# A vision block with top-k attention and routed experts: first images in two shifted copies, first norm on VectorE, and the last steps in another order with other PSUM banks and rows stored by image

### Which function is being tuned?

```python
patches = img.reshape(64, 3, 14, 14, 14, 14).transpose(0, 2, 4, 1, 3, 5).reshape(64, 196, 588)
h = concat([cls_tok, token, patches @ W.T + b]) + ...pos       # 64 x 198 x 128
xn = layernorm(h)
Q, K, V = 8 heads of 16 from xn
attn = Q @ K.T / 4
topv, top_idx = top_k(attn, 26)                                # of 198 keys, per query
h = h + (softmax over the kept keys, zero elsewhere) @ V @ Wo.T + bo
xn2 = layernorm(h)
affinity = softmax(xn2 @ gate_weight).T                        # 16 experts
gating, index = top_k(affinity, 24)                            # each expert takes 24 of 198 tokens
x_e = gelu(xn2[index] @ w1 + b1) @ w2 + b2
out = h + scatter_add(index, gating * x_e)
```

### Which lines change?

The first group's strips are loaded in two shifted copies instead of three: six transfers an image instead of nine, seven matmuls of 84 partitions for a patch row instead of five of 126. Weights for both layouts are turned at the start. The first group's norm runs on VectorE, around the folding of the biases; all other groups' norms stay on GpSimd. In the steps after the last tile the orders of TensorE, ScalarE and VectorE are changed, the last two groups use other PSUM banks for the gather and the experts, and the last group's gathered tokens lie in another buffer. The last group's output rows are finished, copied and stored image by image. The helpers `centre` and `refine` move out of the GpSimd block and take the engine as an argument. The hidden layer and the rows of the experts take the group as an argument; those hunks only pass it on and are left out here.

```diff
     CP = C * P
     QS = -(-P // SH)
+    SH0 = 2
+    QS0 = P // SH0
...
+        tokWT0 = PT[0][0:SH0 * CP, 0, 0, :, :].rearrange("p h l -> p (h l)")[:, 0:QS0 * D] \
+            .rearrange("p (q d) -> p q d", q=QS0)
         setup_room = PT[1][:, 0, :, :, :].rearrange("p c h l -> p (c h l)")
...
+        XG_LAST = PT[0][:, 0, 0, :, :].rearrange("p h l -> p (h l)")[:, 0:G * SLOTS] \
+            .rearrange("p (e i k) -> p e i k", e=NX, i=G)
+
+        def gathered_of(g):
+
+            return XG if g < NG - 1 else XG_LAST
+
+        def parts_of(g):
+
+            return 1 if g < NG - 1 else G
+
+        def rows_in(g, i):
+
+            return pD[0] if g < NG - 1 else pD[i]
+
+        def gather_in(g, i):
+
+            return (pD if g < NG - 2 else pT if g < NG - 1 else (pS[0], pO))[i]
+
+        def experts_in(g, a):
+
+            return (pD if g < NG - 1 else (pA, pS[1]))[a]
+
         def turned_late(g, r):
...
+
+        def per_row(v):
+
+            return v.rearrange("p (r a) -> p r a", a=1).broadcast_to([LC, R, D])
+        def centre(eng, src, x, r, step, n):
+
+            eng.tensor_scalar(r[:, 1, :], r[:, 0, :], -1.0 / D, None, ALU.mult).then_inc(step, 1)
+            eng.wait_ge(step, 2 * n + 1)
+            eng.tensor_tensor(x[:, :, :], src[:, :, :], per_row(r[:, 1, :]), ALU.add).then_inc(step, 1)
...
+        def refine(eng, x, r, exped, done, made, n):
+
+            eng.wait_ge(exped, 2 * n + 2)
...
+            eng.tensor_tensor(x[:, :, :], x[:, :, :], per_row(r[:, 4, :]), ALU.mult).then_inc(made, 1)
 
...
-                load_strips(sp, 0, i, STRIPS, x_first[i])
+                load_strips(sp, 0, i, range(SH0 * C), x_first[i])
...
-                    dst = out[G * g:G * g + G] if s.known() else out[bass.ds(G * g, G)]
-                    sp.dma_start(dst.rearrange("b (c p) d -> p b c d", p=LC),
-                                 Y[:, :, :].rearrange("p (b c) d -> p b c d", b=G)) \
-                      .then_inc(stored, 16)
+                    n = G // parts_of(g)
+                    for i in range(parts_of(g)):
+                        sp.wait_ge(y_copied, g + 1 + i)
+                        sp.dma_start(out[G * g + n * i:G * g + n * (i + 1)].rearrange("b (c p) d -> p b c d", p=LC),
+                                     Y[:, 2 * n * i:2 * n * (i + 1), :].rearrange("p (b c) d -> p b c d", b=n)) \
+                          .then_inc(stored, 16)
 
...
                 if t == 13 and s.runs(0):
-                    refine(xn, rstd, var_exp, newton, xn_made, s.group(0))
+                    if s.group(0):
+                        refine(pool, xn, rstd, var_exp, newton, xn_made, s.group(0))
                 if t == 13 and s.runs(2):
 
                     g = s.group(2)
...
             def fold_and_split_biases():
+
+                dve.wait_ge(h_copied, 1)
+                centre(dve, Hs, xn, rstd, centred, 0)
 
...
+                refine(dve, xn, rstd, var_exp, newton, xn_made, 0)
...
             pick_tables(NG - 2)
+            weigh_tables(dve, NG - 2, 0)
+            weigh_tables(dve, NG - 2, 1)
             drain(after, 2, 3, 1)
             drain(between, 2, 3, 4)
-            weigh_tables(dve, NG - 2, 0)
-            weigh_tables(dve, NG - 2, 1)
             drain(lambda s, t: route_alone(s), 2, 3, TAIL)
             pick_tables(NG - 1)
...
-            for n in range(QS):
-
+            for n in range(QS0 + QS):
                 act.wait_ge(wt_done, n + 1)
-                rows = min(SH, P - SH * n) * CP
-                act.activation(tokWT[0:rows, n, :], pT[n % 2][0:rows, 0:D], ACT.Copy).then_inc(wt_copied, 1)
+                if n < QS0:
+                    act.activation(tokWT0[:, n, :], pT[n % 2][0:SH0 * CP, 0:D], ACT.Copy).then_inc(wt_copied, 1)
+                else:
+                    rows = min(SH, P - SH * (n - QS0)) * CP
+                    act.activation(tokWT[0:rows, n - QS0, :], pT[n % 2][0:rows, 0:D], ACT.Copy).then_inc(wt_copied, 1)
...
                     act.wait_ge(m1_done, past(2 * g))
-                    act.wait_ge(y_done, g)
-                    act.activation(XG[:, :, i, :], pD[i][:, 0:SLOTS].rearrange("p (e k) -> p e k", e=NX), ACT.Copy) \
+                    if g < NG - 1:
+                        act.wait_ge(y_done, g)
+                    else:
+                        act.wait_ge(pv_done, NG - 1)
+                    act.activation(gathered_of(g)[:, :, i, :], gather_in(g, i)[:, 0:SLOTS].rearrange("p (e k) -> p e k", e=NX), ACT.Copy) \
                        .then_inc(xg_copied, 1)
                 if t == 11 and s.runs(2):
...
+                    if g < NG - 2:
+                        act.preload_act_table_set(EXP_LN_TABLES)
                 if t == 19 and s.runs(2):
                     inv_std(xn2[s.parity(2)], rstd2, centred2, squared2, var2_exp, s.group(2))
...
                     g = s.group(4)
-                    act.wait_ge(y_done, g + 1)
                     act.wait_ge(stored, past(16 * g))
-                    act.activation(Y[:, :, :], pD[0][0:LC, 0:R * D].rearrange("p (r d) -> p r d", r=R), ACT.Copy) \
-                       .then_inc(y_copied, 1)
+                    for i in range(parts_of(g)):
+                        rows = slice(R // parts_of(g) * i, R // parts_of(g) * (i + 1))
+                        act.wait_ge(y_done, g + 1 + i)
+                        act.activation(Y[:, rows, :], rows_in(g, i)[0:LC, rows.start * D:rows.stop * D]
+                                       .rearrange("p (r d) -> p r d", d=D), ACT.Copy).then_inc(y_copied, 1)
 
             def body(s):
...
             drain(others, 1, 4, 13)
+            drain(others, 1, 3, 18, 20)
             drain(others, 1, 2, 23)
             drain(others, 2, 3, 2)
-            drain(others, 1, 3, 18, 20)
             drain(others, 2, 4, 0)
             drain(others, 1, 3, 21, 23)
-            drain(others, 2, 4, 2, 4)
-            drain(others, 2, 3, 12)
-            drain(others, 2, 4, 5)
-            drain(others, 2, 3, 14)
-            drain(others, 2, 4, 7, 13)
+            drain(others, 2, 4, 2, 4, 5)
+            drain(others, 2, 3, 12, 14)
+            drain(others, 2, 4, 7)
             drain(others, 2, 3, 18, 20)
+            drain(others, 2, 4, 13)
             drain(others, 3, 4, 0)
             drain(others, 2, 3, 21, 23)
...
 
-                r, part = divmod(n, QS + 1)
+                sh, qs, w = (SH, QS, tokWT) if g else (SH0, QS0, tokWT0)
+                r, part = divmod(n, qs + 1)
                 i, c = divmod(r, 2)
                 dst = pA[0:LC, r * D:r * D + D]
-                if part < QS:
-                    kp = min(SH, P - SH * part) * CP
-                    lo = XPAD + P * (LC * c - 2) + SH * part
+                if part < qs:
...
             pe.wait_ge(ident_ready, 1)
             pe.wait_ge(wsorted, 1)
-            for n in range(QS):
+            for n in range(QS0 + QS):
                 pe.wait_ge(wt_copied, past(n - 1))
-                cols = min(SH, P - SH * n)
-                src = wsort[:, SH * n * CP:(SH * n + cols) * CP]
+                first, cols = (SH0 * n, SH0) if n < QS0 else (SH * (n - QS0), min(SH, P - SH * (n - QS0)))
...
             pe.wait_ge(zero_ready, 4)
             for i in range(G):
-                pe.wait_ge(x_first[i], 16 * SH * C)
-                for n in range(i * (R // G) * (QS + 1), (i + 1) * (R // G) * (QS + 1)):
+                pe.wait_ge(x_first[i], 16 * SH0 * C)
...
                     g, i, c = s.group(3), (t - 18) // 2, t % 2
-                    if i == 0:
+                    if i == 0 and g < NG - 2:
                         pe.wait_ge(y_copied, g)
+                    if i == 0 and g == NG - 2:
+                        pe.wait_ge(hotS_copied, R * g)
+                    if i == 1 and g == NG - 1:
+                        pe.wait_ge(lex_made, NG)
                     pe.wait_ge(hotG_made, R * g + 2 * i + c + 1)
                     if c == 0:
                         pe.wait_ge(hotG_made, R * g + 2 * i + 2)
-                    ins = pe.matmul(pD[i][:, 0:SLOTS], xn2[s.parity(3)][:, 2 * i + c, :], hotG[:, 2 * i + c, :, 0:CAP],
+                    ins = pe.matmul(gather_in(g, i)[:, 0:SLOTS], xn2[s.parity(3)][:, 2 * i + c, :], hotG[:, 2 * i + c, :, 0:CAP],
                                     start=c == 0, stop=c == 1)
                     if c == 1:
...
                         pe.wait_ge(xg_copied, G * (g + 1))
-                    hidden(a, part)
+                        if g >= NG - 2:
+                            pe.wait_ge(y_copied, NG - 2)
+                            pe.wait_ge(rank_copied, g + 1)
+                    hidden(g, a, part)
...
                 if t in (11, 12, 13, 14) and s.runs(4):
 
                     g, r = s.group(4), t - 11
                     i, c = divmod(r, 2)
                     pe.wait_ge(xs_copied, G * g + G)
+                    if g == NG - 1:
+                        pe.wait_ge(y_copied, g)
                     pe.wait_ge(hotS_copied, R * (g + 1))
```

(113 more changed lines are left out.)

### What did one profiled run look like?

How to read it: one execution, slowest core, us unless ns; L and a number is a source line. 1 busy time by engine, 2 the same in 40 slices (tenths; PEclk the granted TensorE clock), 3 DMA queues, 4 the chain that set the end, 5 groups by cost and what they waited for, 6 DMA issues and landing times.

```text
span 2079.9 us, 53880 instructions
## 1 busy us (share of the span) xinstructions
PE 1822.6 (88%) x14763; PEld 1480.9 (71%) x14763; DVE 1960.0 (94%) x9749; ACT 1326.0 (64%) x4572; POOL 1130.5 (54%) x2066
## 2 busy tenths in 40 slices
PE   3677989999889998988999898899989888998878
PEld 2556777777777777767777787777777677777656
DVE  1999999999999999999999999999999999999951
ACT  1344676666667676676767667676766767676563
POOL 3245555655555565555556555556555565655540
PEclk8777889999988999998899999889999999999987
DMA  9744324444433444442345443235544333540000
GB/s 112 112 59 59 44 42 59 67 56 65 57 46 47 62 66 56 66 59 42 46 66 66 55 67 60 38 48 66 64 57 66 51 48 47 66 63 5 18 5 9
DMA packets 152693, 113.74 MB, mean 55 GB/s; under 512 B 13562, under 2 KB 148072, under 8 KB 152392
## 3 DMA queue, kind: packets, MB, share of 16 engines
q1 hardware_dynamic: 152392, 110.30, 39.4%
HBM read 90.98 MB, written 6.49 MB: 47 GB/s over the span
## 4 chain that ended last, share of the span: by engine, by line
DVE 67%; PE 11%; issue 7%; POOL 6%; ACT 5%; DVEq 0%; POOLq 0%; ACTq 0%
DVE left L750 39%; DVE top L737 28%; POOL prob L643 4%; PE pS L1146 2%; PE pD L1403 2%; PE pA L1104 2%; ACT hotG L930 1%; PE pD L1188 1%; PE pT L1447 1%; ACT H L986 1%; ACT hotG L928 1%; POOL hotG L379 1%; POOL topex L554 1%; ACT ex L1057 1%; ACT PT L884 1%
## 5 line engine op out<-in xcount | busy, mean ns | idle before, releaser
L750 DVE MATCH_REPLACE8 left<-top,left 128x198 f32<-128x198 f32 x2400 | 819.6, 349 | 0.0
L643 POOL TENSOR_TENSOR prob<-left,ex 128x198 f32<-128x198 f32 x800 | 473.8, 608 | 524.0 <-DVE left L750 448.1
L737 DVE MAX8 top<-left 128x8 f32<-128x198 f32 x2400 | 743.8, 353 | 0.0
L1057 ACT ACTIVATE ex<-pS,nmax 128x198 f32<-128x198 f32 x800 | 296.2, 423 | 145.9 <-DVE left L750 131.5
L1447 PE MATMUL pT<-ident,prob 128*99 128x128 f32 x1600 | 353.9, 307 | 23.2 <-POOL prob L643 22.5
L1447 PEld LDWEIGHTS pT<-ident,prob 128*99 128x99 f32 x1600 | 236.2, 178 | 147.8 <-issue 88.6
L1049 ACT ACTIVATE nmax<-top 128x2 f32<-128x2 f32 (+1 forms) x384 | 79.6, 207 | 377.2 <-issue 282.7
L1146 PE MATMUL pS<-KT,QM 128*128 128x198 f32 x1024 | 264.0, 382 | 59.4 <-ACT ex L1057 58.6
L1104 PE MATMUL pA<-tokWT,X 126*99 126x128 f32 (+1 forms) x1280 | 281.4, 364 | 23.7 <-DMA X<-in_x_dram 23.7
L1104 PEld LDWEIGHTS pA<-tokWT,X 126*99 126x99 f32 (+1 forms) x1280 | 265.7, 282 | 25.3 <-issue 14.4
L750 DVE MATCH_REPLACE8 left<-top,pS 128x198 f32<-128x198 f32 x800 | 276.4, 353 | 0.0
(11 more groups left out here) (190 smaller groups left out, 3282.2 us busy)
## 6 DMA issues: line engine op xcount, KB each, us to landing
X<-in_x_dram SPq DMA_DIRECT2D x192, 150.1 KB
X<-in_x_dram SPq DMA_DIRECT2D x192, 149.3 KB
X<-in_x_dram SPq DMA_DIRECT2D x192, 148.5 KB
HR<-Hs SPq DMA_DIRECT2D x32, 198.0 KB
out_dram<-Y SPq DMA_DIRECT2D x32, 198.0 KB
QM<-QT SPq DMA_DIRECT2D x248, 24.8 KB, 1.9
PT<-in_L_tok_W_dram SPq DMA_DIRECT2D x1, 294.0 KB, 3.0
PT<-in_L_ffn_b_dram SPq DMA_DIRECT2D x6, 8.0 KB
```

The costliest lines, as they stand in the source:

```text
L643: pool.tensor_tensor(prob[:, q.buf, :], left[:, q.buf, :], ex[:, q.buf, :], ALU.mult) \
L737: dve.max(top[:, q.t, at:at + 8], src).then_inc(top_found[r], 1)
L750: dve.match_replace(left[:, q.buf, :], what, src, TAKEN).then_inc(taken[r], 1)
L1057: act.activation(ex[:, q.buf, :], pS[q.bank][:, q.cols], ACT.Exp, bias=nmax[:, q.t:q.t + 1]) \
```

### How fast was the old version?

| What | Value |
|---|---|
| Time, median of 3 runs | 2072.92 us (2070.77 to 2074.01) |
| The profiled execution: its time, its span | 2081.62 us, 2079.9 us |
| VectorE busy | 1960.0 us, 94% of the span |
| TensorE busy, ScalarE, GpSimd | 88%, 64%, 54% |
| VectorE busy, 0 to 40 us | 0.60 us |
| VectorE busy, 60 to 140 us | 79.98 us |
| VectorE busy, 1980 to 2000, 2000 to 2020, 2020 to 2040, 2040 to 2060, 2060 to 2080 us | 19.89, 4.59, 5.49, 4.01, 0.00 us |
| TensorE busy in the same five stretches | 15.83, 18.87, 15.86, 16.86, 13.96 us |
| Granted TensorE clock in the same five | 0.84, 0.78, 0.64, 0.76, 0.91 |

### Did it help?

The kernel now needs 0.77% less time.

| | before | after |
|---|---|---|
| Time, median of 5 runs each | 2074.01 us (2070.77 to 2077.76) | 2059.85 us (2054.30 to 2060.86) |
| Ratio | | 0.9923, 95% interval 0.9910 to 0.9936 |
| The profiled execution: time, span | 2081.62, 2079.9 us | 2056.29, 2054.6 us |

The kernel is faster by 0.77%, about 16.0 us of 2074 (13.3 to 18.7); the two medians lie 14.2 us apart.

The account below looks back on a forecast made before the run. VectorE's top-k stream fills the middle; only the setup before it and the steps after it can shrink. Start about 8 us plus end about 5 (1 to 9) gave 2060 us, between 2053 and 2067, chance of faster 0.93.

Parts of the forecast that it names:

- The start: Setup before VectorE's first score: fewer strips, dearer matmuls and the norm on VectorE together save about 8 us.
- The end: Steps after the last score: gather moved into TensorE's gap, free banks, halved stores; about 5 us saved, from 1 to 9.
- Six strips fewer: Start, image loading: six fewer strips ahead of the second image, at 1.36 us each, bring it 8.1 us earlier.
- Two more matmuls a patch row: Start, TensorE: seven matmuls plus one for position instead of five plus one; second image's rows cost about 1.7 us more.
- The norm on VectorE: Start, first group's norm: wide and small operations faster on VectorE than on GpSimd, saving about 2 us.
- The bias splitting behind the norm: Start: bias splitting now stands behind the norm and may return some tenths of a us of the gain.
- moves the stream whole: VectorE's top-k stream is busy almost without a gap, so time won ahead of it shifts all of it earlier.
- The way to the other side: Stream stalls for second group's strips, late affinities delay the end 4 us: about 2077 us; chance of slower 0.02.
- moving one step into the 2.76 us: End, TensorE: the 5.47 us gather of the group before goes into the 2.76 us idle for the last group's norm.
- a clock that might return: End, hidden layer: 16 matmuls took 3.28 us, later 1.72; with the gap filled some of that may return.
- free PSUM banks and halved stores: End: free banks and halved stores save about another microsecond.
- The late affinities: End: last group's affinities now stand behind both hidden-layer halves; in the slower case they delay the end by 4 us.

### Why the prediction came out right, and where it was wrong

The kernel was forecast at 2060 us, 2053 to 2067, and took 2059.85. Two causes make up the measured 16.0 us, about one half each. The start: VectorE's stream of top-k work begins 8.3 us earlier (at 44.62 us instead of 52.96, averages over the executions), and with the change at the start made alone the kernel took 7.5 us less. The end: the work behind the last tile is shorter, and with the change at the end made alone the kernel took 10.4 us less.

**The start was right term by term.** Six strips fewer were to bring the second image 8.1 us earlier: it was there at 32.5 us on average over three executions with three copies and at 24.7 over five with two, 7.8 us. Two more matmuls a patch row were to cost 1.7 us: from the second image's arrival to the first copy of the embedding's result went 5.5 us before and 7.2 after, in every execution. The norm on VectorE was to save about 2 us: from that copy to the transposes of the normed rows went 8.15 us before and 5.99 after, 2.16. Together 8.3, forecast about 8. The bias splitting behind the norm cost nothing: VectorE still waited 0.57 us for the projection afterwards. These three terms are read from traces; only their sum was tried by a run.

**That it moves the stream whole was right.** The stream took 1942.4 to 1945.6 us in eight executions, 1944.3 on average with either start; the start alone and the end alone add up to the whole within the intervals. The way to the other side, a stream that stalls for the second group's strips, did not happen: VectorE's idle time ahead of a tile's first maxima came to 3.9 us in the whole execution before and 2.9 us after.

**The end was forecast too small, and from the wrong term.** Of the 5 us, about 4 were to come from moving one step into the 2.76 us in which TensorE waits for the last group's norm, the gather of the last group but one (the matmuls that collect the tokens of each expert), and from a clock that might return with this gap filled. About one microsecond was to come from free PSUM banks and halved stores. Both sizes failed. With the start changed and this gather moved, and nothing else of the end, the kernel took 0.9965 of the time of before on the same chip, with the start alone 0.9964: the gather gives 0 us, with about 4 to either side. With everything else of the end on top it took 0.9922, another 8.9 us (about 4 to 14). Taken in the other order, the whole change with this gather alone put back took 0.9932: the rest of the end then gives 6.6 us and the gather 2, each with about 5 to either side. So the rest of the end carries 6.6 to 8.9 us where about one was forecast, and the table loads that the change leaves out, which are part of it, do not stand in the forecast at all.

Where the 8.9 us went can only be read from two traces, which differ by 9.5 us behind the stream. TensorE waits 2.6 us less for copies that stood behind a table load (0.5 instead of 3.1), 0.7 us less for the output's copy before the last gather, and 0.6 us less for the gathered tokens' copy. The stretch from the start of the last group's output rows to the end of the span, with copy and store by halves, takes 7.3 us instead of 8.3. The rest, about 4.7 us, is mostly TensorE work that ran at 1.2 GHz in the one execution and at 2.4 GHz in the other: the hidden layer's two halves took 3.49 us each in the one, 1.88 and 3.06 in the other. These parts were not run one by one, so their shares are not shown by runs, and whether the new order brings the better clock or the execution happened to get it is open.

**With the gap filled the clock did not come back in the trace.** Four matmuls that do nothing useful, put into the gap without changing any order, shortened the wait for the norm from 2.76 to 0.18 us; the gather behind them still took 4.52 us, as in an execution with the gap open, and the time behind the stream was 75.5 us against 75.7. The 2.7 us by which that kernel's timed runs were faster (0.4 to 5.2) stay open.

**The late affinities cost nothing in the trace.** The last group's affinities, now behind both halves of the hidden layer, were named as a price of up to 4 us. In the whole change VectorE's work on them ended at 2021.3 us, and TensorE's own earlier steps kept it until 2024.23, when it first used the result.

That the total came out so close is luck at the end: a term forecast at about 4 us gave 0 to 2, another forecast at about 1 gave 7 to 9, each known to 4 or 5 us, and the two errors partly cancelled. The start's 8 us were forecast for the right reasons.

### What carries over to other kernels?

Where one engine's stream fills the middle of a kernel, count what stands ahead of it and behind it separately. Price the part in front from arrival to arrival: the transfers saved, the matmuls added, the engine that does the norm. In the tail, list by name what the busiest engine waits for, beside the longest instruction. Here waits of 0.6 to 1.9 us, two of them behind a table load that nothing later needs, came to 3.9 us between two traces, while moving the largest block of work gave 0 to 2 us in the timed runs. Two profiled executions lay 11 us further apart here than the medians, so a part's size should come from several of them.

### What did the runs show of the hardware that was not expected?

The same TensorE schedule behind the stream was granted different clocks in different executions. By the windows view of the kernel before (us; busy us and instructions of TensorE, its weight loads, VectorE, ScalarE and GpSimd; granted clock, DMA share, GB/s), around the hidden layer and the steps behind it:

```profile
2030.00:2040.00 10.00, 9.42 (x42) 8.20 (x41) 3.37 (x12) 2.40 (x4) 0.00 (x0) 0.50 0.01 2
2040.00:2050.00 10.00, 8.67 (x88) 5.53 (x86) 1.96 (x4) 4.55 (x10) 0.00 (x0) 0.52 0.00 1
```

and of the kernel with the start alone, the same steps some 11 us earlier:

```profile
2020.00:2030.00 10.00, 7.63 (x57) 6.56 (x55) 3.35 (x11) 5.70 (x9) 0.00 (x0) 0.84 0.00 1
2030.00:2040.00 10.00, 9.28 (x109) 7.02 (x110) 1.96 (x4) 1.74 (x5) 0.00 (x0) 0.80 0.01 2
```

In the first TensorE ran at 1.2 GHz almost throughout (0.50 and 0.52), while it was busy 9.42 and 8.67 of 10 us; in the second it was mostly at 2.4 GHz (0.84 and 0.80). In both the clock was 1.00 before the waits for the norm (2.76 us) and for the router's input (0.79 us) and fell to 0.50 just behind them. In the second it was back at 1.00 from 2022 to 2026 us; in the first it stayed at 0.50 from 2026 to 2048 us, with TensorE busy without a break from 2034 to 2040, and was back at 1.00 from 2050. The length of the wait for the norm did not decide the fall: it came as well behind 0.18 us, with the gap filled, and behind 0.72 us, in the whole change.

The time behind the stream differs by 4.5 us between these two executions, so a single trace of such a tail can show a gain or a loss that the order of the work did not make. What decides between the two was not found.
